# Joint scan-and-attention loop: when GpSimd adds a half state, where attention heads are scaled, and the order of the tail

### What does this kernel compute?

```python
# state space: 256 channels x 16 states, over 1024 tokens
h = h * exp(dt[:, :, None] * A) + (dt * xt)[:, :, None] * Bt[:, None, :]
y = einsum('bdn,bn->bd', h, Ct) + xt * D
...
out = (y * silu(x_gate)) @ W_out + b_out
res = out + x
x = x + layernorm(res) * ln_g + ln_b

# cosine attention: 8 heads of 64 columns
p = exp(l2norm(q) @ l2norm(k).T * 16 - 16)
out = (p @ v) / clip(p.sum(axis=-1, keepdims=True), 1e-6)
x = x + out @ Wo
```

### Which lines change?

It has five parts.

1. GpSimd's addition of step j waits, beside what it waited for, until the scan of step j+1 is done.
2. The two copies of end states (L534, L545) become `tensor_reduce` with max over one element.
3. The heads are scaled on VectorE (`head_scale`, after step 4h+7) instead of GpSimd; the last head's inverse and scaling come after the second gate and `keep_x_dve`.
4. In the tail the state's work goes ahead of the attention's: `scan_out_pe` before `cosine_out_pe` on TensorE, `close_add_dve` before `cosine_add_dve` on VectorE, the state's norm before the other on GpSimd.
5. `cross_pool` waits for the masked keys before its addition.

```diff
             if half == 1:
                 v.wait_ge(end_kept, s + 1)
-                v.tensor_copy(to[:, :, 0], h_end[:, s, :]).then_inc(h_init, 1)
+                v.tensor_reduce(out=to[:, :, 0], in_=h_end[:, s, :].unsqueeze(2), axis=AX.X,
+                                op=ALU.max).then_inc(h_init, 1)
...
             if half == 0:
-                v.tensor_copy(h_end[:, s, :], to[:, :, HALF]).then_inc(end_kept, 1)
+                v.tensor_reduce(out=h_end[:, s, :], in_=to[:, :, HALF:HALF + 1], axis=AX.X,
+                                op=ALU.max).then_inc(end_kept, 1)
...
+        def head_scale(v, hd):
+            rows = slice(CD * (hd % 2), CD * (hd % 2) + CD)
+            v.wait_ge(inv_in, 16 * (hd + 1))
+            v.tensor_tensor(att_all[rows, hd // 2, :], o_kept_rows[rows, hd % 2, :], inv_rows[rows, :],
+                            ALU.mult).then_inc(o_normed, 1)
...
                 if heads and j % 4 == 1 and j > 4:
                     head_inverse(v, own, j // 4 - 1)
-            if heads:
-                head_inverse(v, own, CH - 1)
+                if heads and j % 4 == 3 and j > 4:
+                    head_scale(v, j // 4 - 1)
             if scan:
                 gate_half(v, own, 1)
...
                 g.wait_ge(p_done, j + 1)
+                if j + 1 < STEPS:
+                    g.wait_ge(scan_done, j + 2)
                 if j >= 1:
                     g.wait_ge(y_added, j)
-                if heads and j % 4 == 0 and j > 4:
-                    g.wait_ge(o_normed, j // 4 - 1)
                 g.tensor_tensor(y[:, :, at], y[:, :, at], h[:, j % RING, :, 1:], ALU.add).then_inc(y_added, 1)
...
-                if heads and j % 4 == 3 and j > 4:
-                    scale_head(j // 4 - 1, j + 1)
-            if heads:
-                scale_head(CH - 1, STEPS)
-                g.wait_ge(o_normed, CH)
...
             g.wait_ge(z_ready, z_made)
+            g.wait_ge(k_ready, 1)
             xb = x_all[:, bass.ds(b * NT, NT), :]
...
                 loop_pe(pe, True, scan)
-                cosine_out_pe(pe)
                 if scan:
                     scan_out_pe(pe, True)
+                cosine_out_pe(pe)
...
                 if scan:
                     close_pool(g, b + 1)
+                    norm_pool(g, 1, of_scan)
                 norm_pool(g, 3)
-                if scan:
-                    norm_pool(g, 1, of_scan)
-                    g.wait_ge(scan_rstd_ready, 4)
+                g.wait_ge(rstd_ready, 8)
...
                 if scan:
                     keep_x_dve(v, own, b + 1)
-                cosine_add_dve(v, own, b, 3)
+                head_inverse(v, own, CH - 1)
+                head_scale(v, CH - 1)
                 if scan:
                     close_add_dve(v, own, 1)
+                cosine_add_dve(v, own, b, 3)
                 norm_x(v, own, b, 3, j + 3)
```

More of the change, by code:

```diff
@@ L584, in add_y @@
                 g.wait_ge(p_done, j + 1)
+                if j + 1 < STEPS:
+                    g.wait_ge(scan_done, j + 2)
                 if j >= 1:
                     g.wait_ge(y_added, j)
-                if heads and j % 4 == 0 and j > 4:
-                    g.wait_ge(o_normed, j // 4 - 1)
                 g.tensor_tensor(y[:, :, at], y[:, :, at], h[:, j % RING, :, 1:], ALU.add).then_inc(y_added, 1)
[L591 to L595, removed]
-                if scan:
-                    g.wait_ge(y_added, added)
-                g.tensor_tensor(att_all[rows, hd // 2, :], o_kept_rows[rows, hd % 2, :], inv_rows[rows, :],
-                                ALU.mult).then_inc(o_normed, 1)
             if scan:
```

### What did one profiled run look like?

The page is one execution under the profiler, slowest core; times in us unless marked ns, Lnnn a source line. Parts: engine busy times, 40 slices in busy tenths (PEclk is TensorE's granted clock), DMA queues, the critical chain, the costliest instruction groups (busy, mean ns, idle before and its releaser), DMA issues.

```text
span 3719.2 us, 39690 instructions
## 1 busy us (share of the span) xinstructions
PE 2858.7 (77%) x11888; PEld 1641.0 (44%) x11888; DVE 2624.4 (71%) x5095; ACT 1227.9 (33%) x2161; POOL 605.5 (16%) x369
## 2 busy tenths in 40 slices
PE   3215989986989986989988899920059899898898
PEld 2003754333754333754336653310036455465554
DVE  6996588986588986588985781047656765766767
ACT  3223317644317643317642245533410101101001
POOL 2433001552001552001551000110200000000000
PEclk9557799998799998799997899965569989899899
DMA  4001000001000001000101000050000000000000
GB/s 143 0 0 40 1 1 12 21 15 45 1 1 9 24 15 45 1 1 9 24 15 44 1 1 24 21 113 0 11 20 0 0 11 0 11 0 0 11 0 11
DMA packets 57541, 65.14 MB, mean 18 GB/s; under 512 B 27723, under 2 KB 46656, under 8 KB 56768
## 3 DMA queue, kind: packets, MB, share of 16 engines
q1 hardware_dynamic: 57408, 63.51, 6.3%
HBM read 45.22 MB, written 9.88 MB: 15 GB/s over the span
## 4 chain that ended last, share of the span: by engine, by line
PE 53%; DVE 31%; issue 6%; ACT 3%; POOL 2%; DMA 2%; DVEq 1%; SPq 0%; ACTq 0%; POOLq 0%
PE psum L1606 13%; DVE arena L541 10%; PE psum L1674 5%; DVE arena L536 4%; PE psum L383 3%; PE psum L937 3%; PE psum L792 3%; PE psum L772 3%; PE psum L1051 3%; PE psum L955 2%; PE psum L1093 2%; PE psum L269 2%; PE psum L783 2%; DVE arena L534 1%; PE psum L1649 1%
## 5 line engine op out<-in xcount | busy, mean ns | idle before, releaser
L383 PE MATMUL psum<-arena,weights 128*128 128x512 f32 (+1 forms) x1024 | 524.4, 594 | 5.6 <-ACT arena L458 5.6
L1606 PE MATMUL psum<-weights,arena 128*128 (+1 forms) x3072 | 507.5, 329 | 0.4 <-DVE arena L1799 0.4
L458 ACT ACTIVATE arena<-psum,minus_scale 128x512 f32<-128x512 f32 x512 | 350.3, 685 | 264.1 <-PE psum L383 262.3
L1802 DVE SCALAR_TENSOR_TENSOR arena<-psum,arena 128x384 f32<-128x384 f32 x480 | 295.2, 617 | 163.9 <-PE psum L1606 163.5
L1606 PEld LDWEIGHTS psum<-weights,arena 128*128 128x128 f16 x3072 | 303.4, 99 | 203.8 <-issue 8.9
L541 DVE TENSOR_TENSOR_SCAN arena<-weights,arena 128x1026 f32<-128x1026 f32 x128 | 377.0, 2946 | 18.4 <-ACT weights L451 3.8
L589 POOL TENSOR_TENSOR arena<-arena 128x1024 f32<-128x1024 f32 x128 | 274.7, 2146 | 589.4 <-DVE arena L548 587.3
L246 POOL TENSOR_SCALAR shifted<-mean_var 128x4 f32<-128x4 f32 x40 | 9.7, 241 | 1539.7 <-DVE mean_var L223 1539.2
L1836 DVE SCALAR_TENSOR_TENSOR x_all<-psum,arena,x_all 128x256 f32 x512 | 217.3, 479 | 12.2 <-PE psum L1674 10.2
L1674 PE MATMUL psum<-weights,arena 128*128 (+1 forms) x512 | 220.8, 593 | 1.5 <-ACT arena L1708 1.5
L383 PEld LDWEIGHTS psum<-arena,weights 128*128 128x128 f32 (+1 forms) x1024 | 166.4, 163 | 99.8 <-ACT arena L458 12.5
(11 more groups left out here) (302 smaller groups left out, 5021.8 us busy)
## 6 DMA issues: line engine op xcount, KB each, us to landing
arena<-arena SPq DMA_DIRECT2D x64, 128.0 KB, 2.3
arena<-head_inv SPq DMA_DIRECT2D x32, 256.0 KB, 3.5
weights<-in_qkv SPq DMA_DIRECT2D x2, 3072.0 KB, 17.0
weights<-gate_upT_kept SPq DMA_DIRECT2D x4, 1408.0 KB, 6.1
x_all<-in_x SPq DMA_DIRECT2D x4, 1024.0 KB, 11.8
weights<-in_cWkv SPq DMA_DIRECT2D x4, 1024.0 KB, 10.1
out<-x_all SPq DMA_DIRECT2D x4, 1024.0 KB, 4.4
weights<-downT_kept SPq DMA_DIRECT2D x4, 640.0 KB, 7.1
```

Source lines behind the costliest of these rows:

```text
L383: pe.matmul(psum[0:rows, 3 + turn % 2, :], value_and_ones(kt, hd), expd[:, i % 2, :], start=kt == 0, stop=kt == NT - 1).then_inc(pv2_done, 1)
L458: a.activation(expd[:, i % 2, :], psum[:, i % 3, :], ACT.Exp, bias=minus_scale[:, :], scale=SCALE / QK ** 2).then_inc(exp_done, 1)
L1606: last = pe.matmul(psum[:, k, 0:W3], zT_parts[:, of_z, c, k * P:(k + 1) * P], w_parts[:, c, e, of_w, :], start=c == 0 and i == 0, stop=c = ...
L1802: step_ = v.scalar_tensor_tensor(qkv[:, k, :], src, router_w[:, k, bass.ds(e, 1)], qkv[:, k, :], ALU.mult, ALU.add)
```

### What were the times without the change?

| what | value |
|---|---|
| median of 3 runs | 3720.64 us (3718.87 to 3720.78) |
| profiled execution: its own time | 3720.9 us |
| profiled execution: span of the trace | 3719.2 us |
| busy, share of the span: TensorE | 2858.7 us, 77% |
| VectorE | 2624.4 us, 71% |
| ScalarE | 1227.9 us, 33% |
| GpSimd | 605.5 us, 16% |
| scan of batch 0 alone | about 98 to 284 us of the span |
| joint loops | about 612 to 809, 1172 to 1369, 1732 to 1928 us |
| heads of batch 3 alone | about 2252 to 2414 us |

### Faster or slower?

Change in run time: -2.1%.

The changed kernel takes **3639.68 us** (median of 4 runs, 3638.92 to 3641.8) against 3720.22 us for the kernel before: ratio 0.9787, 95% interval 0.9774 to 0.9799. That is 80.5 us less; 72 were predicted, and the time lies in the predicted range (3627 to 3685). The profiled execution took 3639.56 us with a span of 3637.8, so the span is 81.4 us shorter than before.

What follows compares the result with a forecast made beforehand. VectorE, held by GpSimd additions, was taken to set the pace, with TensorE close behind in joint loops. Gains of 23.0 + 3 x (14.0 + 1.9) + 1.3 = 72.0 us from 3720.9 gave 3649 us, range 3627 to 3685.

Steps and rivals of the forecast that it cites:

- What bounded the kernel: VectorE sets the pace in batch 0's scan (busy 181 of 189 us) and joint loops (200 of 208), TensorE close behind.
- The scan alone: Batch 0, first scan to second gate: 162.1 us instead of 185.1, a gain of 23.0 us.
- The reduce costs nothing: End-state reduces replacing copies: not held beside a GpSimd addition, since the one-input reciprocal isn't; cost taken as nothing.
- rival 1: End-state reduces are held like the copies: about 27 us gained in all, 3694 us; chance 0.07.
- The joint loop: Three loops, gain 14.0 us each: VectorE's sum 177.8 us against TensorE's 173.6, 1.4 of the 4.2 surplus paid.
- The tail: After e (TensorE's end of the heads' matmuls) in each joint loop: loss 7.1, gains 7.45 and 1.5, together 1.9 us.
- Batch 3's tail: Tail of batch 3: VectorE scales the head in 1.23 us instead of 2.53, a gain of 1.3 us.
- `cross_pool`: Its wait frees the masked keys' L866, up to 4.2 us a batch, but the result waits with the queries: gain nothing.
- Rival 2: GpSimd additions slide into the next scan, which they clear by only 0.14 to 0.6 us: 36 us gained, 3685 us; chance 0.08.
- Rival 3: Right after each scan the addition holds P, 1.95 us a step: about 123 us slower, 3844 us; chance 0.03.

Runs made afterwards that it cites:

- the wait of `close_pool` alone: The changed kernel with GpSimd's two 4.5 us additions waiting until the last head is scaled, the inverse left late: 3632.44 us, ratio 0.9771.

### Why was the prediction right, point by point?

**What bounded the kernel.** Right. VectorE's held scans set the pace of the scan alone; with the wait the scans are free, without it (everything else changed) they are held again. In the joint loop the held copies count nearly as much: of VectorE's 192.4 us before, the scans took 19.4 more than when free, and the copies 16.5.

**The scan alone**, 23.0 predicted, 23.35 measured. Steps of 4.98 us in the first half and 4.88 in the second (4.99 and 4.89 predicted), and 6.83 for the one with the gate (7.0).

**The reduce costs nothing.** Right: 115 to 157 ns, also in the 36 of 64 L534 that lie wholly inside an addition. The copy in its place took 0.98 in the median, so rival 1 is what would have happened with the copy left in: 3677 us measured, where rival 1 said 3694. But the reason that the prediction takes from the rows, that the reciprocal has one input too, does not decide it: the copy and L559 (a `tensor_scalar`) also have one tensor input, and both are held. On that ground alone the choice would have been luck. The Trainium skill ("SBUF — State Buffer", Who interferes with whom) says that a reduce never contends with GpSimd on trn2; these rows agree. The Trainium skill's rule in the same section, that whoever issues first holds the other off, agrees too: with the wait the addition is under way and the head scaling takes 1.84 to 2.41 us in the loop; without it the scaling starts first and takes 1.21, and the addition's time grows (75.5 against 68.7 us for the 32 of a joint loop).

**The joint loop**, 14.0 predicted, 14.94 measured. TensorE's floor of 168.0 is what ends it (168.48): between the spread of C for step 1 and for step 31 TensorE was idle for 11.5 us before and 0.1 after. Most of that stretch (columns of the earlier trace rows):

```profile
598.00:761.00 163.00, 162.88 (x523) 65.89 (x522) 156.64 (x136) 119.57 (x190) 60.00 (x29) 1.00 0.09 20
```

VectorE's 31 intervals add up to 176.6 where I had 177.8; in them are seven inverses of 8.8 together (9.4 predicted), six scalings of 12.1 (13.1) and the gate of 2.0 (2.1). Of the 4.2 us by which I put VectorE above TensorE I let 1.4 be paid; the loop stands 0.5 above the floor, so VectorE's lead covered nearly all of it. With heads on GpSimd it is at 168.06.

What the prediction did not see here is how little the loop needs. I treated wait, reduce and scaling on VectorE as one step, and when I had to price them singly I went wrong three times: 3 us for the wait alone (10.1 measured), 2 to 4 for all but the wait (8.5), and too little for the reduces alone (8.6). The missing point was that P and W run on beside GpSimd once no held instruction (a copy or a scan) stands ahead of them. Each half brings VectorE's 31 intervals to about 182.9 us, and the loop to 173 to 175; both together, with the moved heads, bring it to the floor, where the rest of their worth is lost.

**The tail**, +1.9 a batch predicted, +1.79 to +2.07 measured, and term by term: -7.1, +7.45 and +1.5 against -6.73, +6.98 and +1.54 in the first batch, some -6.4, +7.4 and +1.06 in the other two. The loss has the cause named: without the hold and with an early inverse the output matmul starts 14.2 us after e instead of 18.4, right behind the state's matmuls (tail 33.9 against 39.5), and with the hold alone removed 3.7 us go (3.9 implied by the prediction's 7.1 and 3.2). The 1.5 for the output matmul was a choice between 0 and 3.7; the 13.3 us behind the 3.7 were low, at a granted clock of 1.00 it took 14.02.

**Batch 3's tail**, 1.3 predicted, 1.65 measured, in part by luck. The way to the output matmul is 1.2 us shorter (11.04 to 9.87); the rest is in that matmul, 16.49 before and 16.02 after, which took 15.85 to 17.07 in the other kernels with the same code there. **`cross_pool`**, 0 predicted: the run without its wait shows no difference.

**The rivals.** Rival 2 (additions that slide into the next scan) did not come: none of the 128 scans exceeds 2.297. Rival 3 (P held by the addition) did not come: none of the 128 P exceeds 1.224.

**Where the prediction was low.** The measured gain is 8.5 us above 72 by the medians, 9.4 by the two profiles. Of the 9.4, about 3.7 is in the stages of the table: 0.35 in the scan alone, 3 x 0.94 in the joint loops, the rest in the tails. The 5.6 us outside them had no term. For the 2.0 in the loop of batch 3's heads the granted clock is the difference that the rows show, near its start (before, then after):

```profile
2247.00:2260.00 13.00, 12.46 (x30) 4.19 (x31) 0.00 (x0) 5.87 (x9) 0.00 (x0) 0.78 0.00 0
```

```profile
2171.00:2184.00 13.00, 12.59 (x38) 4.55 (x38) 0.00 (x0) 7.53 (x12) 0.00 (x0) 0.94 0.00 0
```

Eight more matmuls fit into the same stretch at 0.94 (38 against 30). All 2.0 us lie up to the end of the first 16 value matmul records, before any head is scaled; from there to e the loop takes 154.18 us in both. From its first value matmul the loop takes 166.8 to 166.9 us in the four profiles of kernels that scale heads 0 to 6 on GpSimd; with them on VectorE it takes 164.3 to 164.9 in seven and 167.0 in one (the wait of `close_pool` alone). So chance of the start is not the only reading: the change may help that start, and these runs do not settle it. The time ahead of the first scan (96.9 to 98.4 over the kernels) and the last stage (1270.3 to 1274.2) scatter as well. Why they do stays open.

### What carries over to other kernels?

When the same instruction shows two durations, look for an instruction of the other engine in the gap, and then ask which of its neighbours could stand beside that one without being held: here moving a GpSimd addition by one wait put it beside products with a PSUM input and, together with the reduces, saved 23 us of 185 (9 without them). Look at every instruction in the new place, down to one of two columns: with the copies left there 38 of the 80 us would have been lost. And after such a move, go through the ends of the loops, where a late small step (a 0.2 us reciprocal behind a gate) and the hold that it ran into cost more than whole scalings inside the loop.

### What did the runs show of the hardware that was not expected?

- Two removals of stalls on one engine are not additive in either direction: 9.1 and 1.6 gave 23.35 us in the scan alone; 10.1 and 8.6 gave 14.94 in the joint loop (with the moved heads), where TensorE's floor cuts them off.
- One input does not make a VectorE instruction free of GpSimd's additions: beside one, the copy of two columns took 0.98 us in the median and L559 0.79 to 1.35, while the reduce stayed at 0.15 and the reciprocal at 0.20.
- An output matmul that follows other matmuls without a gap took 14.02 us at a granted clock of 1.00; after an idle stretch it took 15.5 (0.90 over its stretch) to 17.1 us. So the idle 2.9 us ahead of it in the kernel after went with another 1.5 us inside it.
- The last scaling was held for 3.7 us by a GpSimd instruction that had begun only 0.7 us earlier: in such a tail less than a microsecond decides over nearly four.
